# Causal mask of the second pass of attention: a -1e30 matmul on TensorE in place of two GpSimd selections per head

## The diff under test

The setup makes a second 128 by 128 bf16 tile, `mask_k`, zero on and above the diagonal and -1e30 below it. In `shifted` each of the four matmuls of a head now leaves its accumulation open, and a bf16 matmul of the identity with `mask_k` is added on the diagonal block's 128 columns: 4 more matmuls per head, 256 in all. GpSimd's two selections per head are gone with their semaphores, and `weigh` waits for the exponential of its last head instead of for GpSimd.

```diff
+            mask_k = sb("mask_k", [P, P], BF16)
...
+                pool.memset(mask_k[:], 0.0).then_inc(s_pm, 1)
...
-                pool.wait_ge(s_pm, 3)
+                pool.wait_ge(s_pm, 4)
...
+                pool.affine_select(out=mask_k[:], in_=mask_k[:], compare_op=ALU.is_ge, fill=MASKED, base=0,
+                                   pattern=[[1, P]], channel_multiplier=-1).then_inc(s_pm2, 1)
...
-                @block.gpsimd
-                def _(pool):
-                    def cut_future(n, hd):
-
-                        pool.wait_ge(s_ex, n * NQ + hd + 2)
-                        pool.sem_inc(s_go, 1)
-                        first = ex[:, hd, 0:2 * T].rearrange("p (b t) -> p b t", b=2)[:, :, 0:P]
-                        pool.affine_select(out=first, in_=first, compare_op=ALU.is_ge, fill=0.0, base=0,
-                                           pattern=[[0, 2], [1, P]], channel_multiplier=-1)
-                        other = ex[:, hd, 2 * T - P:2 * T + P].rearrange("p (b t) -> p b t", b=2)
-                        pool.affine_select(out=other, in_=other, compare_op=ALU.is_ge, fill=0.0, base=0,
-                                           pattern=[[0, 2], [1, P]], channel_multiplier=-1).then_inc(s_cut, 1)
-
-                    with pool.Fori(0, N) as n:
-                        for hd in range(NQ):
-                            cut_future(n, hd)
...
-                            last = nc.tensor.matmul(p_st[:, end - wide:end], kz[:, par, hd % 2, b * P:(b + 1) * P],
-                                                    qs[:, par, hd // 2, T - wide:T], start=True, stop=True)
+                            nc.tensor.matmul(p_st[:, end - wide:end], kz[:, par, hd % 2, b * P:(b + 1) * P],
+                                             qs[:, par, hd // 2, T - wide:T], start=True, stop=False)
+                            last = nc.tensor.matmul(p_st[:, COL[b]:COL[b] + P], idb[:], mask_k[:],
+                                                    start=False, stop=True)
                         last.then_inc(s_ss, 1)
...
-                        pe.wait_ge(s_cut, n * NQ + HALF * (half + 1))
+                        pe.wait_ge(s_ex, n * NQ + HALF * (half + 1) + 1)
```

More of the change, by code:

```diff
@@ L1152, in attention_pool @@
                                            channel_multiplier=1).then_inc(s_pm2, 1)
-                pool.wait_ge(s_pm2, 6)
+                pool.wait_ge(s_pm2, 7)
                 pool.tensor_copy(place[:], place_f[:]).then_inc(s_pm2, 1)
@@ L1253, in two_block_kernel @@
             s_qm = sem("t_queries_shifted")
-            s_cut = sem("t_future_cut")
-            s_go = sem("t_cut_started")
             s_ex = sem("t_exp")
```

## The program it belongs to

```python
def _L1_attn_ref(x, Wk, Wv, Wq, Wp, bp):
    b, t, c = x.shape                      # 8, 512, 128
    scale = c ** (-0.5)
    k = x @ Wk
    v = x @ Wv
    q = jnp.einsum('btc,qcd->bqtd', x, Wq)         # 8 heads of 16
    wei = jnp.einsum('bqtd,bsd->bqts', q, k) * scale
    causal = jnp.tril(jnp.ones((t, t), dtype=bool))
    wei = jnp.where(causal, wei, -jnp.inf)
    wei = jax.nn.softmax(wei, axis=-1)
    out = jnp.einsum('bqts,bsd->btqd', wei, v)
    out = out.reshape(b, t, -1)
    return out @ Wp + bp
```

## The kernel as it stood

| | |
|---|---|
| median of 3 runs | 1320.98 us |
| profiled execution, its own time | 1322.91 us |
| its span in the profile | 1320.9 us |
| TensorE busy over the span | 1091.2 us (83%) |
| VectorE, ScalarE, GpSimd busy | 994.1, 723.7, 329.5 us |
| the attention's turns | about 656 to 977 us of the span |
| in the 40 us from 776 to 816 | TensorE busy 31.93, VectorE 24.12, ScalarE 13.60, GpSimd 5.85 us; granted TensorE clock 0.87 |
| granted clock, 4 us stretches 788, 792, 796, 800, 804, 808 | 1.00, 0.62, 0.52, 0.90, 0.67, 1.00 |
| one GpSimd selection on `ex` | 408 ns, 128 of them |

### Profiler output for the unedited kernel

One profiled execution on the slowest core, in us unless ns is written; L12 is line 12 of the kernel. 1 busy time (PEld: TensorE's weight loads), 2 busy tenths in 40 slices (PEclk: granted clock), 3 DMA queues, 4 the chain that ended last, 5 costly groups with the idle time before them and its releaser, 6 DMA issues. The chain is left out here.

```text
span 1320.9 us, 17280 instructions
## 1 busy us (share of the span) xinstructions
PE 1091.2 (83%) x5107; PEld 820.5 (62%) x5107; DVE 994.1 (75%) x1599; ACT 723.7 (55%) x960; POOL 329.5 (25%) x357
## 2 busy tenths in 40 slices
PE   4278745999999999976787777777748799999998
PEld 3145424888888888854455455555427588888886
DVE  7579956899899899986556556665462589999997
ACT  2369966878887887752133443334323455555553
POOL 2000003555555555531011111111101111111110
PEclk9689967999999999996688998879867899999999
DMA  3010001000000000000000000000004000000000
GB/s 82 15 51 0 0 24 41 0 1 0 0 0 0 0 0 0 0 6 1 0 3 14 17 16 8 12 12 16 16 17 119 0 1 9 8 8 8 8 8 16
DMA packets 30998, 17.75 MB, mean 13 GB/s; under 512 B 10744, under 2 KB 27888, under 8 KB 30960
## 3 DMA queue, kind: packets, MB, share of 16 engines
q1 hardware_dynamic: 30960, 17.28, 4.9%
HBM read 10.98 MB, written 2.10 MB: 10 GB/s over the span
## 5 line engine op out<-in xcount | busy, mean ns | idle before, releaser
L995 POOL PARTITION_BROADCAST e_gb<-e_rows x192 | 260.6, 1359 | 558.0 <-DVE e_hg L920 214.0
L916 DVE TENSOR_TENSOR hg<-hg,e_gb 128x1024 f32<-128x1024 f32 x128 | 170.8, 1335 | 40.3 <-ACT hg L873 24.7
L873 ACT ACTIVATE hg<-e_p_up,b1T 128x512 f32<-128x512 f32 x256 | 162.4, 687 | 69.8 <-PE e_p_up L73 67.9
L1453 ACT ACTIVATE ex<-p_st 128x1280 f32<-128x1280 f32 x64 | 79.3, 1239 | 165.5 <-PE p_st L1364 165.2
L934 DVE TENSOR_TENSOR e_g_lo<-hg,e_g_hi 128x1024 fp32r<-128x1024 f32 x128 | 156.1, 1220 | 4.3 <-ACT e_g_hi L883 2.6
L873 ACT ACTIVATE e_hg<-e_p_up,bT 128x512 f32<-128x512 f32 x128 | 81.2, 686 | 124.8 <-PE e_p_up L73 112.9
L1528 DVE TENSOR_REDUCE mxs<-p_s 128x1 f32<-128x128 f32 x240 | 100.5, 482 | 58.8 <-PE p_s L1329 58.0
L883 ACT ACTIVATE e_g_hi<-hg 128x1024 fp32r<-128x1024 f32 x128 | 135.6, 1059 | 4.0 <-DVE hg L916 4.0
L1327 PE MATMUL p_s<-kz,qs 128*128 128x512 f32 x240 | 92.4, 472 | 49.4 <-DVE mxs L1528 43.2
L1273 POOL TENSOR_SCALAR_AFFINE_SELECT ex<-ex 128x256 f32<-128x256 f32 x64 | 26.2, 409 | 322.3 <-ACT ex L1453 322.3
L71 PE MATMUL e_p_acc<-e_g_hi,w_hi 128*128 128x512 f32 x256 | 101.9, 398 | 1.0 <-DVE e_g_lo L934 1.0
(11 more groups left out here) (331 smaller groups left out, 2399.8 us busy)
## 6 DMA issues: line engine op xcount, KB each, us to landing
xres<-in_L_attn_x_dram SPq DMA_DIRECT2D x8, 256.0 KB, 4.9
hg<-in_L_ffn_w_dram SPq DMA_DIRECT2D x1, 2048.0 KB, 8.3
w_raw<-in_L_ffn_w_dram SPq DMA_DIRECT2D x4, 512.0 KB, 5.9
ob<-pob SPq DMA_DIRECT2D x64, 32.0 KB, 1.9
ob_den<-pob SPq DMA_DIRECT2D x64, 32.0 KB, 1.9
out_dram<-xres SPq DMA_DIRECT2D x8, 256.0 KB, 2.3
wr<-in_L_ffn_W_dram SPq DMA_DIRECT2D x1, 1024.0 KB, 5.4
az<-in_L_ffn_A_dram SPq DMA_DIRECT2D x12, 32.0 KB, 3.6
```

The source lines that it names most:

```text
L873: last = nc.scalar.activation(h[:, e % 2, c, :], p_up[:, e % B, c, :], act_fn, bias=bias_up[:, e, c:c + 1])
L916: nc.vector.tensor_tensor(g[:, e % 2, :, :], h[:, e % 2, :, :], gb[:, e % 2, :].unsqueeze(1).broadcast_to([P, 2, T]), ALU.mult).then_inc(s ...
L995: pool.partition_broadcast(gb[:, e % 2, :], rows_in[row:row + 1, (e // ROWS) % 2, :], channels=P).then_inc(s_gb, 1)
L1453: nc.scalar.activation(ex[:, hd, :], p_st[:, 0:1280], ACT.Exp, scale=SCALE).then_inc(s_ex, 1)
```

## A guess before measuring

The prediction took TensorE, the busiest engine, exchanging work with VectorE, as the bound in the attention turns. Terms 14 + 3 - 1 = +16 us, rounded down to +14, gave 1335 us, range 1325 to 1345.

## On the chip

Change in run time: +1.1%.

The changed kernel takes 1338.2 us (median of 4 runs, 1332.79 to 1339.86) against 1322.08 us for the kernel before (median of 4 runs, 1319.61 to 1326.37): ratio 1.0113, interval 1.0074 to 1.0152, so it is slower by about 16 us. The profiled execution is the fastest of the four, 1332.79 us at a mean granted clock of 0.919; the other three had 0.906 to 0.911. Differences read between the two traces therefore add up to 10 us and not to 16.

The account below looks back on a forecast made before the run.

Parts of the forecast that it names:

- The removal buys next to nothing: GpSimd's selections stand beside the TensorE-VectorE exchange; taking them away gains about 1 us at the very end, next to nothing in other turns.
- the tail: End of the last turn, where TensorE waited 2.3 us for selections: removal gains about 1 us, two selections of 0.408 plus a handover.
- The price of a mask: Four added matmuls per head on TensorE: 0.32 us at full clock, up to 0.84 lower; taken as 0.4, 3.2 per turn.
- The share that is felt: Full turns: waits for VectorE hide part of the masks; 60 to 65% felt, 2 us per turn, 14 us in seven.
- The last turn: Scores and exponentials alternate over one buffer, so each mask is felt at both clocks: about 3 us.
- The other side, the clock: TensorE idles less, clock stays at 2.4 GHz; each turn wins back some 4 us, net about 1312 us; chance of faster 0.08.
- The sum: Whole kernel: 14 us in full turns plus 3 in the last turn less 1 for the last selection, +16 us.
- the lowering: The sum of +16 us rounded down to +14 for masks that cost less next to each other.

## Afterwards

### Why the prediction was right, and where it was off

**The cause.** The kernel got 16 us slower because 256 small matmuls were put on TensorE, the busiest engine of the attention. With them added and GpSimd's selections kept, the kernel takes 1341.62 us, ratio 1.0151; with the selections taken away and no masks added, 1320.44 us, ratio 0.9983. The forecast was 1335 us, slower; measured were 1338.2 us, inside the range of 1325 to 1345. Direction and size came out. Several terms of the sum did not, and their errors nearly cancelled.

**The removal buys next to nothing: right, but the tail was mis-sized.** GpSimd stood beside the exchange of the other engines, and 50 us less on it moved nothing in the full turns. For the end of the last turn the prediction took 1 us, the two selections and a handover. The traces show 2.56 us: from the start of the last exponential to the end of the attention 20.41 us become 17.85. 0.93 us is the earlier start; the rest is the 32 matmuls of the last weighing, which ran in 2.36 us instead of 4.02. TensorE idles 1.33 us ahead of them instead of 2.26, and then works at a granted clock of 1.00 instead of 0.58. The interval is 17.85 us in all six kernels without selections and 20.4 us in both that have them, so this goes with the selections and not with chance.

**The price of a mask: right at the lower clock, a quarter too small at the full one.** The prediction read it from a group of scores for the maxima that already carried the same masks, less the unmasked group behind it: 0.32 us per head at full clock, up to 0.84 at the lower level. With a quarter of the time at the lower level these two give 0.45 us, but it took 0.4, or 3.2 us per turn. Where the masks now stand, such a group takes 1.15 us instead of 0.73 at the full clock, 0.42 more, and 2.14 instead of 1.31 at the lower, 0.83 more; the matmul behind the last mask loses another 0.07 us at the full clock. The step that was off is the subtraction: the masked group of 1.05 us stood behind a matmul of 512 columns, the unmasked one of 0.73 behind a mask. The unmasked group takes 0.64 us behind a matmul of 512 columns, and 1.05 less 0.64 is 0.41. With six heads at the full clock and two at the lower, as in the turn looked at, the masks of a turn cost 6 x 0.42 + 2 x 0.83 = 4.2 us, not 3.2. TensorE's busy time grew by less, 3.15 us at an equal mean clock (32.51 to 35.66). About 0.5 us of the difference is that TensorE worked about 1 us less at the lower level in that turn; the rest is open. The page "TensorE: Matmul & The Clock Gate" of the Trainium skill, section "Back-to-back issue gap", gives about 81 ns per matmul of 128 columns in a stream of weight loads and matmuls, an estimate of 0.32 us for four. In the place where they were added the four take 105 ns each, and the measurement decides; that the prediction's 0.32 us is the same figure comes from its unlike groups.

**The share that is felt: near in size, wrong in its picture.** Predicted were 60 to 65% of the price, 2 us per full turn, 14 in seven. At equal clock a turn grew by 2.36 us (41.52 to 43.88), 16.5 us in seven turns. That is 56% of the 4.2 us priced by groups, or 75% of the 3.15 us that TensorE was busier; which of the two terms was off depends on the one it is measured by. And the share is not spread over the heads. With masks in heads 1 and 6 alone the kernel takes 1322.24 us (ratio 1.0013). Head 1's masks are hidden, because TensorE waits for VectorE's queries right behind them (0.38 us in the changed kernel, 0.83 before). Head 6's are paid, 0.44 us per turn: TensorE waits behind them too, but for ScalarE, which itself waits for matmuls that stand behind these masks. With masks in heads 3 and 4 alone it takes 1335.64 us (ratio 1.0116), as much as with all eight (1338.2 us, ratio 1.0113) within the scatter: those masks run at the lower clock and stand ahead of work on the way to VectorE's maxima, about 1.3 us per turn, and every turn of that kernel runs at a low granted clock (0.85, where most unmasked turns have 0.88 or 0.92). So the time is what the masks of some heads cost, with what the granted clock takes or gives back on top, and not one share of every mask.

**The last turn: the number by luck.** Predicted were 3 us, with every mask felt as scores and exponentials alternate over one buffer. With the masks in the last turn alone the kernel takes 1323.4 us, 3.0 more than with none, and the stretch up to its last exponential grows from 23.25 to 25.86 us. But the masks of heads 1 to 4 are not felt there. ScalarE's exponential of head 4 stands behind an instruction of the next layer's router that waits for VectorE, and this starts 15.42 to 15.44 us behind the first exponential in all eight kernels, with no masks, one or two. Only heads 5 to 7 are felt, where the two kernels take 7.81 and 10.43 us. In the profiled run of the changed kernel this second part took 8.52 us at a granted clock of 0.99, against 8.51 at 0.60 before the change, so there the whole turn did not grow (23.93 and 23.95 us).

**The other side, the clock: there, but too small to turn the sign.** The prediction named a clock that stays full in the waits as the way to a faster kernel, with some 4 us won back per turn and 1312 us in all (16 us of cost less seven times 4 us would be 1309). Some turns show it: one turn of the changed kernel was granted 0.96 and took 42.22 us, 1.7 less than the masked turn at 0.88 and 0.7 more than an unmasked turn at 0.88; turn 0 took 39.13 us at 0.96, where it took 40.73 at 0.83 before. But the turns 1, 3, 4 and 5 were at 0.88 and took about 44 us. With every mask issued twice the time rises by another 14.4 us, nearly in proportion.

**The sum.** From the traces: 16.5 + 2.6 - 2.6 = 16.5 us, against 16.1 measured. The agreement is better than its terms, since the first uses one pair of turns (other pairs at 0.88 give 2.3 to 2.8 us a turn) and the second a last turn that the changed kernel's own trace does not show. The predicted sum was 14 + 3 - 1 = 16, lowered to 14 for masks next to each other: the turns and the gain of the tail were both taken too small and nearly cancelled, and the lowering was wrong, since in place the masks cost more and not less.

### What to carry to other kernels

Work moved from an idle engine to the busiest one costs time even if the idle engine's work was longer (50 us of selections gone, 16 us lost). Price the new instruction where the same one already stands in the trace, at both clock levels, and subtract only groups with the same neighbour ahead of them. Then ask head by head what TensorE does behind it. Ahead of a wait it is free only if what ends the wait does not itself hang on the delayed matmuls: head 1's masks were hidden, head 6's paid in full. Ahead of the work that another engine is waiting for it is paid, and at the lower clock it costs twice as much. Look also for waits from outside the loop's own pattern, as for the router's instruction in the last turn. If masking must go to TensorE, the order of the work decides which masks are paid.

### What the runs showed of the hardware

- A wait that is 0.93 us shorter was worth 2.56 us: the 32 matmuls behind it then ran in 2.36 us at a granted clock of 1.00, and not in 4.02 us at 0.58 (in the kernel with both masks and selections 3.81 us at 0.60).
- Leaving six of eight masks out of a turn did not make it shorter: 44.08 to 44.63 us at 0.85 with heads 3 and 4 masked (turns 1 to 5), 43.88 to 44.32 us with eight in the turns at 0.88 (42.22 in the one at 0.96). The part "The HAM clock gate" of the same page of the Trainium skill says that the throttled state is the default and that activity releases it. The trace agrees insofar as the clock of 0.50 follows the waits for the maxima. In the turn with all heads masked, where TensorE was busy 1.92 us of the 2 us ahead of the wait and not 1.43 as with two heads masked, it comes about a microsecond later; but among turns without masks the moment varies as well.
- A second mask matmul right behind the first is cheaper by itself: with every mask twice, the group of a head takes 1.38 us instead of 1.15 at the full clock (754.61 to 755.99) and 2.56 instead of 2.14 at the lower (807.67 to 810.23), half of what the first mask adds. The time rose even so by 14.4 us for the second 256, against 17.8 for the first (1320.44 to 1338.2), so more of the price was felt. In the timeline of the kernel with every mask twice, at the full clock, the second mask adds some 0.05 us to a pair that takes 0.25 (787.09 to 787.34 in the kernel after):

```profile
998.10 0.36 PE L1348 MATMUL p_st<-qs,kz 128*128 128x256 f32 x1
...
998.30 0.23 PE L1350 MATMUL p_st<-mask_k,idb 128*128 128x128 bf16 x1
...
998.37 0.22 PE L1352 MATMUL p_st<-mask_k,idb 128*128 128x128 bf16 x1
...
998.40 0.48 PE L71 MATMUL p_a<-at_hi,wp_hi 128*128 128x512 f32 x1
```
